# Transposing every block of the first stage on VectorE, in a two-layer graph kernel

**Profiler page.** How to read it: one execution, slowest core, us unless ns; L and a number is a source line. 1 busy time by engine, 2 the same in 40 slices (tenths; PEclk the granted TensorE clock), 3 DMA queues, 4 the chain that set the end, 5 groups by cost and what they waited for, 6 DMA issues and landing times.

```text
span 2709.5 us, 45243 instructions
## 1 busy us (share of the span) xinstructions
PE 2468.8 (91%) x17989; PEld 2246.7 (83%) x17989; DVE 2271.9 (84%) x2885; ACT 2034.3 (75%) x2115; POOL 572.2 (21%) x439
## 2 busy tenths in 40 slices
PE   5888888888888888888699999999999999999998
PEld 4666676667666766767599999999999999999998
DVE  5777787777877777767799999999999999999995
ACT  4554554555545554545799999999999999999996
POOL 0000000000000000000033333333333343333343
PEclk9999999999999999999799999999999999999999
DMA  9999999999999999999455555555555555555551
GB/s 219 236 231 219 225 233 230 203 231 225 237 219 214 224 220 228 215 207 223 177 193 195 211 213 207 202 193 194 198 213 211 209 197 193 194 202 212 210 209 71
DMA packets 366946, 565.06 MB, mean 209 GB/s; under 512 B 17424, under 2 KB 255120, under 8 KB 333968
## 3 DMA queue, kind: packets, MB, share of 16 engines
q1 hardware_dynamic: 358800, 541.19, 74.5%
q0 software_dynamic: 7936, 20.98, 2.6%
HBM read 553.72 MB, written 8.39 MB: 207 GB/s over the span
## 4 chain that ended last, share of the span: by engine, by line
PE 51%; DVE 0%; POOL 0%; ACT 0%; issue 0%; DVEq 0%; POOLq 0%; ACTq 0%
PE ps L827 34%; PE ps L815 17%; DVE t L748 0%; DVE t L199 0%; ACT t L713 0%; ACT t L191 0%; POOL o L690 0%; POOL out_x L693 0%; POOL rstd L686 0%; POOL ve L682 0%; DVE y L778 0%; DVE st L781 0%; DVE mv L783 0%; DVE rden L773 0%; DVE high L199 0%
## 5 line engine op out<-in xcount | busy, mean ns | idle before, releaser
L827 PE MATMUL ps<-Haug,pt 128*128 128x129 f32 x8192 | 1007.4, 275 | 0.0
L827 PEld LDWEIGHTS ps<-Haug,pt 128*128 128x128 f32 x8192 | 955.9, 191 | 6.6
L705 ACT COPY pt<-ps 128x1024 f32<-128x1024 f32 x448 | 688.1, 1536 | 9.2 <-PE ps L815 9.2
L713 ACT ACTIVATE t<-t,shift_bias 128x2048 f32<-128x2048 f32 x256 | 650.9, 2543 | 3.8 <-DVE t L748 3.8
L191 ACT ACTIVATE t<-r_wide,leak_cols 128x2048 f32<-128x2048 f32 x256 | 651.3, 2546 | 1.1 <-PEq L206 1.1
L748 DVE SCALAR_TENSOR_TENSOR t<-a_ring,t 128x2048 f32<-128x2048 f32 x256 | 578.2, 2285 | 0.0
L370 ACT CAST ah<-ps 128x512 fp32r<-128x512 f32 x576 | 335.7, 585 | 318.9 <-PE ps L549 298.0
L561 PE MATMUL ps<-ah,xh 128*128 128x512 f32 x1024 | 473.0, 462 | 109.8 <-DVE al L456 109.4
L815 PE MATMUL ps<-ident,t 128*128 128x128 f32 x4096 | 535.8, 274 | 15.2 <-ACT t L713 15.2
L373 ACT CAST ah<-vt 128x512 fp32r<-128x512 f32 x448 | 278.1, 621 | 288.9 <-DVE vt L447 256.0
L199 DVE CUSTOM_DVE_ANT_0 t<-a_ring,t,high 128x2048 f32<-128x2048 f32 x192 | 451.8, 2353 | 48.9 <-DVE high L199 37.6
(11 more groups left out here) (62 smaller groups left out, 1205.5 us busy)
## 6 DMA issues: line engine op xcount, KB each, us to landing
a_ring<-in_adj SPq DMA_DIRECT2D x400, 1024.0 KB, 6.3
a_ring<-in_adj SPq DMA_DIRECT2D x448, 256.0 KB, 9.5
xg<-in_x POOLq DMA_DIRECT2D x16, 256.0 KB, 5.8
hg<-in_L_gnn_h POOLq DMA_DIRECT2D x16, 256.0 KB, 8.3
x_scratch<-x POOLq DMA_DIRECT2D x16, 256.0 KB, 8.2
x1r<-x_scratch POOLq DMA_DIRECT2D x64, 64.0 KB, 2.6
out_x<-o POOLq DMA_DIRECT2D x64, 64.0 KB, 1.9
Haug<-in_x SPq DMA_DIRECT2D x9, 256.0 KB, 8.0
```

The source lines that it names most:

```text
L705: act.copy(pt[:, q % 2], quota_ps[:, q % 2]).then_inc(moved, 1)
L713: act.activation(t[e][:, chunk(c)], t[e][:, chunk(c)], ACT.Exp, scale=-MASKED_BY, bias=shift_bias[:, e:e + 1]).then_inc(row_exp, 1)
L827: last = pe.matmul(ps[:, OUT + e, 0:HC], pt[:, q % 2, n * P:(n + 1) * P], Haug[:, blk, :], start=(blk == 0), stop=(blk == NB - 1))
```

**Starting point.**

| what | value |
|---|---|
| time, median of 3 runs | 2711.16 us (2710.58 to 2712.56) |
| profiled execution, its own time | 2711.25 us |
| its span | 2709.5 us |
| PE / DVE / ACT / POOL busy | 91% / 84% / 75% / 21% |
| PE busy, slices 2 to 19 (first stage) | 8 tenths |
| PE busy, slices 21 on (second stage) | 9 tenths or more |
| DMA busy, slices 1 to 19 / 21 on | 9 tenths or more / 4 to 5 tenths |

**Reference program.**

```python
# layer 1: a matrix product, mixed with h, added to x, normalised by rows
x = layernorm(x + 0.9 * (adj @ x) + 0.1 * h)
# layer 2: attention over the rows of adj
H = x @ W.T + b
s, r = H @ a_s, H @ a_r
e = leaky_relu(adj * s + adj * r.T, 0.2)
att = softmax(where(adj > 0, e, -9e15), axis=1)
x = layernorm(x + att @ H)
```

**Change tried.**

- All 64 blocks of a group are transposed by VectorE, two half-blocks (2 x 256 rows) in one instruction of 512 columns. TensorE transposes none.
- A load unit is 256 rows by 2048 columns, as four transfers of 32 partitions in 2 KB pieces: two from SyncE's queue, two from ScalarE's. A ring holds four units.
- Of eight instructions' worth, five ("S") are split into high and low: ScalarE casts the high part, GpSimd subtracts, TensorE multiplies high and low side by side with `xh` (512 columns) and the high part with `xl` (256 columns). Three ("F") are multiplied in plain fp32 (256 columns), with no cast and no subtraction.
- The two halves of the sum are added by VectorE (`sum_prod`). The copies into `r_wide` move out of the groups to the end of the stage.

```diff
-    V_LOADS = 7 * LOADS // 16
-    T_LOADS = LOADS - V_LOADS
+    KINDS = "SFSSFSFS"
+    VT, WT, TB = 4, 3, 5
...
-    adj_squares = adj.rearrange("(g m r) (l q w) -> g l q r m w", m=BANK // Q, r=Q, q=P // Q, w=P)
+    adj_squares = adj.rearrange("(g u m r) (l q w) -> g l u q r m w", u=HALVES, m=MS, r=Q, q=QUADS, w=WQ)
...
+                    for q in range(QUADS // 2):                 # SyncE
+                        sp.dma_start(square_slot[q * Q:(q + 1) * Q, n % RING],
+                                     adj_squares[g, u // HALVES, u % HALVES, q]).then_inc(slot_in[n % RING], 16)
...
+                    for q in range(QUADS // 2, QUADS):          # ScalarE
+                        act.dma_start(square_slot[q * Q:(q + 1) * Q, n % RING],
+                                      adj_squares[g, u // HALVES, u % HALVES, q]).then_inc(slot_in[n % RING], 16)
...
+                def lo(g, k):                                   # GpSimd
+                    i = s_spot(g, k)
+                    pool.wait_ge(hi_done, i + 1)
+                    pool.tensor_tensor(ab[:, i % TB, :, 1, :], vt[:, i % VT], ab[:, i % TB, :, 0, :], ALU.subtract)\
+                        .then_inc(lo_done, 1)
...
+                    act.copy(ab[:, i % TB, :, 0, :], vt[:, i % VT]).then_inc(hi_done, 1)
...
+                    dve.transpose(to.rearrange("p s (m r) -> p s m r", r=Q),
+                                  square_slot[:, n % RING, :, w:w + 2 * Q].rearrange("p m (s w) -> p s m w", s=2))\
+                        .then_inc(v_turned, 1)
...
-                    pe.matmul(ps[:, PROD], xh[:, cols], ah[:, buf(k)], start=(k == 0), stop=False)
-                    pe.matmul(ps[:, PROD], xl[:, cols], ah[:, buf(k)], start=False, stop=False)
-                    pe.matmul(ps[:, PROD], xh[:, cols], al[:, buf(k)], start=False, stop=(k == NB - 1))\
-                        .then_inc(multiplied, 1)
+                    if is_split(k):
...
+                        for s in range(2):
+                            pe.matmul(ps[:, bank], xh[:, l, s0 + s], ab[:, i % TB, s].rearrange("p k n -> p (k n)"),
+                                      start=(l == 0 and p == 0 and s == 0), stop=False)
+                            last = pe.matmul(ps[:, bank, 0:UR], xl[:, l, s0 + s], ab[:, i % TB, s, 0], start=False,
+                                             stop=(end and s == 1))
+                    else:
...
+                        for s in range(2):
+                            last = pe.matmul(ps[:, bank, 0:UR], xf[:, l, s0 - S_BLOCKS + s], wt[:, i % WT, s], start=False,
+                                             stop=(end and s == 1))
```

More of the change, by code:

```diff
@@ L47, in gnn_kernel @@
     GROUPS = N // BANK
-    JW = 512
-    LOADS = N // JW
-    BPL = JW // P
     RING = 4
-    TB = 5
-    TURN_BANKS = 4
-    LAG = 4
-    V_LOADS = 7 * LOADS // 16
-    T_LOADS = LOADS - V_LOADS
[L58 to L71, removed]
-    Q = 32
-    assert GROUPS % 2 == 0
+    Q = 32
+    QUADS = P // Q
+    HALVES = 2
+    UR = BANK // HALVES
+    MS = UR // Q
+    WQ = 512
+    QUARTERS = N // (QUADS * WQ)
+    SBLOCKS = WQ // Q
+    UNITS = QUARTERS * HALVES
+    PAIRS = SBLOCKS // 2
+    SPOTS = UNITS * PAIRS
+    KINDS = "SFSSFSFS"
+    assert len(KINDS) == PAIRS and KINDS[0] == "S"
+    SPLITS, FULLS = KINDS.count("S"), KINDS.count("F")
+    S_BLOCKS, F_BLOCKS = 2 * SPLITS, 2 * FULLS
+    S_SPOTS, F_SPOTS = UNITS * SPLITS, UNITS * FULLS
+    VT, WT, TB = 4, 3, 5
+    assert UNITS % RING == 0 and GROUPS % 2 == 0
     TILES = NB
@@ L117, in gnn_kernel @@
         leak_cols = sb("leak_cols", [P, NB])
-        r_wide = sb("r_wide", [P, N])
         Haug = sb("Haug", [P, NB, HC])
-        a_ring = sb("a_ring", [P, RING * SUB * JW])
-        square_slot = a_ring[:, :].rearrange("p (s m w) -> p s m w", s=RING, m=BANK // Q)
+        a_ring = sb("a_ring", [P, RING * MS * WQ])
+        square_slot = a_ring[:, :].rearrange("p (s m w) -> p s m w", s=RING, m=MS)
+        r_wide = a_ring[:, 0:N]
         with ExitStack() as place:
-            xh = sb("xh", [P, N], F32R, place)
+            xh = sb("xh", [P, QUARTERS, S_BLOCKS, F], F32R, place)
+            xf = sb("xf", [P, QUARTERS, F_BLOCKS, F], F32, place)
         t = [sb("t0", [P, N])]
         high = sb("high", [P, 2, CHUNKS])
-        load_slot = a_ring[:, :].rearrange("p (s a j) -> p s a j", s=RING, a=SUB)
-        chunk_slot = a_ring[:, 0:RING * CW].rearrange("p (s j) -> p s j", s=RING)
-        x_raw = Haug[:, :, :].rearrange("p b c -> p (b c)")[:, 0:N]
+        chunk_slot = a_ring[:, N:2 * N].rearrange("p (s j) -> p s j", s=CHUNKS)
+        x_raw = Haug[:, :, :].rearrange("p b c -> p (b c)")[:, 0:QUARTERS * S_BLOCKS * F]\
+            .rearrange("p (l s f) -> p l s f", l=QUARTERS, f=F)
         const_in = sem("const_in")
-        x_in = [sem(f"x_in{i}") for i in range(XPIECES)]
+        x_in = [sem(f"x_in{i}") for i in range(QUARTERS)]
         ident_done = sem("ident_done")
@@ L138, in gnn_kernel @@
         slot_in = [sem(f"slot_in{i}") for i in range(RING)]
-        chunk_in = [sem(f"chunk_in{i}") for i in range(RING)]
+        chunk_in = [sem(f"chunk_in{i}") for i in range(CHUNKS)]
         wt_turned = sem("wt_turned")
@@ L166, in gnn_kernel @@
         r_turned = sem("r_turned")
-        r_moved = sem("r_moved")
+        r_moved = [sem(f"r_moved{i}") for i in range(2)]
         leak_cols_done = sem("leak_cols_done")
@@ L229, in gnn_kernel @@
             off0 = sb("off0", [P, SUB], F32, L0)
-            PROD, M0, M1, M2 = range(TURN_BANKS, TURN_BANKS + 4)
+            M0, M1, M2, M3 = range(4, 8)
             PER = SUB // 2
             heads_ps = ps[:, M0:M0 + 2, 0:PER * (D + 2)].rearrange("p b (a c) -> p b a c", a=PER)
-            at = {name: k * NB // 64 for name, k in dict(
-                move=2, mix=3, turn=5, add=7, stats=9, means=11, norm=16, x1t=20, x1tm=21, heads=24, headm=26,
-                rturn=30, rmove=31).items()}
@@ L240, in buf @@
[L240 to L257, removed]
@@ L259, in gnn_kernel, with prod_banks, s_spot, f_spot @@
-            WEIGHTS_AT = NB // 4
+            R_BANKS = (0, 1, M2, M3)
+            def prod_banks(g):
+                return ps[:, (g % 2) * HALVES:(g % 2 + 1) * HALVES, :].rearrange("p u (k n) -> p u k n", k=2)
+            def s_spot(g, k):
+                return g * S_SPOTS + (k // PAIRS) * SPLITS + KINDS[:k % PAIRS].count("S")
+            def f_spot(g, k):
+                return g * F_SPOTS + (k // PAIRS) * FULLS + KINDS[:k % PAIRS].count("F")
+            def spot_of_s(i):
+                g, rest = divmod(i, S_SPOTS)
+                unit, nth = divmod(rest, SPLITS)
+                return g * SPOTS + unit * PAIRS + [p for p in range(PAIRS) if KINDS[p] == "S"][nth]
@@ new lines, in spot_of_f, with is_split, first_s @@
+            def spot_of_f(i):
+                g, rest = divmod(i, F_SPOTS)
+                unit, nth = divmod(rest, FULLS)
+                return g * SPOTS + unit * PAIRS + [p for p in range(PAIRS) if KINDS[p] == "F"][nth]
+            def is_split(k):
+                return KINDS[k % PAIRS] == "S"
+            def first_s(k):
+                return 2 * KINDS[:k % PAIRS].count("S") if is_split(k) else S_BLOCKS + 2 * KINDS[:k % PAIRS].count("F")
+            at = dict(move=10, mix=12, summed=18, turn=13, add=23, stats=24, means=25, pool=24, norm=29, x1t=27,
+                      x1tm=35, heads=32, headm=42)
@@ L261, in gnn_kernel @@
+            WEIGHTS_AT = 16
             block = L0.enter_context(nc.Block())
@@ L271, in weights @@
                     sp.dma_start(att[:, 1:2], a_r).then_inc(const_in, 16)
[L273 to L311, removed]
+                def x_piece(l):
+                    for q in range(QUADS):
+                        sp.dma_start(x_raw[q * Q:(q + 1) * Q, l], x_squares[l, q, :, 0:S_BLOCKS]).then_inc(x_in[l], 16)
+                    for q in range(QUADS):
+                        sp.dma_start(xf[q * Q:(q + 1) * Q, l], x_squares[l, q, :, S_BLOCKS:SBLOCKS])\
+                            .then_inc(x_in[l], 16)
@@ new lines, in rows_in, with x1_store, unit_load @@
+                def rows_in(g):
+                    wait(sp, xh_rows_used, g)
+                    sp.dma_start(xg[:, :].rearrange("p (a f) -> p a f", a=SUB), x_groups[g]).then_inc(xg_in, 16)
+                    sp.dma_start(hg[:, :].rearrange("p (a f) -> p a f", a=SUB), h_groups[g]).then_inc(hg_in, 16)
+                def x1_store(g):
+                    sp.wait_ge(x1_done, g + 1)
+                    sp.dma_start(x1_groups[g], x1[:, :, :]).then_inc(x1_out, 16)
+                def unit_load(g, u):
+                    n = g * UNITS + u
+                    if n >= RING:
+                        sp.wait_ge(v_turned, (n - RING + 1) * PAIRS)
+                    for q in range(QUADS // 2):
+                        sp.dma_start(square_slot[q * Q:(q + 1) * Q, n % RING],
+                                     adj_squares[g, u // HALVES, u % HALVES, q]).then_inc(slot_in[n % RING], 16)
```

(247 more changed lines are left out.)

71 lines of the change are left out of this document (24 added, 47 removed).

**Forecast.** The prediction took the first stage to be bound by its loads. At 64 us a group it takes 1024 us instead of 1290, plus 10 us for a longer end: 2711 - 266 + 10 = 2455 us, range 2370 to 2600.

**After the run.** Change in run time: -8.9%.

The changed kernel takes 2469.15 us (median of 5 runs, 2455.11 to 2478.42) against 2712.56 us: a ratio of 0.911, 95% interval 0.907 to 0.914. The forecast was 2455 us. The profiled execution took 2455.11 us, with a span of 2453.1 us; it is the fastest of the five.

What follows compares the result with a forecast made beforehand.

Steps and rivals of the forecast that it cites:

- What bounds the stage: First stage: bound by its loads, DMA engines busy throughout at only 224 GB/s, VectorE's transposes waiting almost only for DMA.
- 60 us of loads: First stage, each group: 8,192 packets in 2 KB pieces, 44.5 + 15 = about 60 us, if two queues keep engines full.
- A fixed 29 ns for each packet: First-stage loads: beyond 283 us at 377 GB/s, the other 227 of 500 us spread over 123,909 packets on 16 engines.
- Engine times: First stage, each group: VectorE 50 us with small steps, ScalarE about 35, TensorE 57, GpSimd 56 at under 1.4 us a subtraction.
- The way to slower: GpSimd's first-stage subtractions at 2.1 us or more need 84 us a group, about 2775 us total; slower given 0.06.
- 64 us a group: First stage: four engines near 55 to 60 us leave bubbles, so 64 us a group, 1024 us instead of 1290.
- 10 us for the end: End of the first stage: becomes longer, adding 10 us to the kernel.

**Why the prediction was right, and which steps failed.**

**The main cause.** The loads of the first stage run at 285 GB/s instead of 224 on DMA engines that are equally busy. This needs two things together: pieces of 2 KB, and transfers to both halves of the partitions at once, which the second queue brings about. With the pieces put back to 512 bytes the kernel took 2688 us (ratio to before 0.983), with all loads on one queue 2709 us (0.991), each close to the kernel before and far from the 2469 us of the change. With both queues kept but set to write the same half in the same order, it took 2593 us (one run). With one queue the rate was near 200 GB/s while it wrote one half, and rose to 350 to 410 where it passed from one half to the other. In the run with small pieces the order of the reads changed as well, so the size of the pieces is not quite alone there. The second queue put into the kernel before, with its 512-byte pieces, gave only 2638 us (0.972). The runs with small pieces and with one queue have all the rest of the change, its transposes on VectorE, its subtractions on GpSimd and its fp32 products; with one of the two features of the loads taken away, all that rest is worth no more than 1 to 2%. No run has the new loads without that rest. It was probably needed too: in the kernel before TensorE was busy for 427 of 500 us, an estimate of 67 us in a group of 79, so a group of 61.6 us would not have left it time for its own transposes.

**What bounds the stage: right.** The prediction put it down to the loads, from VectorE's waits, and expected 60 us of loads for a group. At 285 GB/s the 17.56 MB of a group (16.78 of the matrix, 0.79 of rows) take 61.6 us, which is the length of a group measured. The forecast's 60 us left out the 0.79 MB of rows.

**A fixed 29 ns for each packet: wrong, though its sum came out.** Worked out from a mean of 512-byte and 2 KB packets, it would price 512-byte pieces throughout at 104 us a group; with them a group took 76.8 us. What the mean hid are the two kinds of load in the kernel before: 188 GB/s in 512-byte pieces to 32 partitions at a time, 357 GB/s in 2 KB pieces over all 128. In the changed kernel 2 KB pieces ran at 200 GB/s to one half and at 363 to both, and that the mix came near the forecast's 280 was luck. By the Trainium skill ("SBUF — State Buffer", section "Door 1: The DMA port swizzle"), partitions 0-63 reach eight of the 16 ports and measured 196 GB/s, all 128 partitions 328; the traces agree, with 200 and 357. By the Trainium skill ("SBUF — State Buffer", section "Can I just issue two DMAs to hit both halves?") two transfers to different halves gain only 6%; here they ran at 363 GB/s against 200, and the measurement decides.

**60 us of loads "if two queues keep the engines full": the condition was the weak spot.** The engines' busy share stayed at 1.05 or more even at 200 GB/s, so a full share doesn't show a full rate. SyncE's queue carried 0.79 MB a group more than ScalarE's, the rows that the change moved to it from GpSimd's queue, and fell behind; in the group around 600 us it worked alone for about ten of 61 us, and VectorE waited for up to 11.7 us. With the row loads moved to ScalarE's queue a group took 58.6 us and the kernel 2420 us.

**Engine times: right.** VectorE's transpose took 0.676 us (0.703 used), ScalarE's cast 0.619 (0.621 used), GpSimd's subtraction 1.307 us (under 1.4 used), 52 us a group. TensorE was busy for 54 us of a group (57 used). By the Trainium skill's "GPSIMD Engine Reference" (section 3.1) the estimate was 1.1 us; the trace has 1.307. The way to slower, a subtraction of 2.1 us, did not come: GpSimd's slow 2.04 us for one column belongs to the second stage, and is 2.04 us there again.

**64 us a group and 10 us for the end: both too high, and a longer start was left out.** A group took 61.6 us against 79.0, not 64 against 80.6: 16 x 17.4 = 279 us. But the products of the stage end only 259 us earlier (at 1033.6 instead of 1292.2 us), so the start costs some 20 us more, which the prediction put at nothing: in the first 100 us TensorE is busy 41.1 us, before 64.8. The end grew by 2 us, not 10. That the errors cancel to a few us is luck.

**What to carry to other kernels.**

Read the GB/s beside the DMA share in stretches of a few microseconds: a share of 1.06 stood beside 200 GB/s and beside 363 here. Where transfers must go to 32 partitions at a time, send the two halves of the partitions from two queues, in large pieces, and give both queues the same bytes: here a queue that had fallen behind ran alone at 200 GB/s. A fixed cost per packet worked out from a mean over loads of different shape is no price: look for stretches in which one kind of load runs alone.

**What the runs showed of the hardware.**

- Small pieces cost little on one half of the partitions (188 GB/s in 512 bytes, 200 in 2 KB) and much on both (231 GB/s over 500 us in 512 bytes, 285 in 2 KB, with the same queues; the order of the reads differed too).
- A transfer over 128 partitions whose source has a slowest dimension of four ran on four engines: 98 GB/s at a share of 26.1%, and the kernel took 4254 us.
- A wait for loads also costs clock: in the changed kernel TensorE had no matmul from 593.0 to 600.4 us, and the granted clock was 0.54 from 595 to 600 us and 0.50, the 1.2 GHz level, from 600 to 605. A product of 512 columns took 0.63 us there, 0.40 before the wait.
- A single queue with 2 KB pieces to 32 partitions at a time ran near 200 GB/s within one half, and at 350 to 410 for a short time where its transfers passed to the other half.
